# Extra dense products on TensorE in an attention and mixture-of-experts kernel

### Which function is being tuned?

```python
h = tok(x)                                            # [2, 2048, 256]
z = layernorm(h)
Q, K, V = z @ Wq + bq, z @ Wk + bk, z @ Wv + bv
scores = einsum('bsh,bswh->bsw', Q, K[window]) / sqrt(256)     # window: 2 left, 2 right
h = h + einsum('bsw,bswh->bsh', softmax(where(valid, scores, -inf)), V[window])
xf = layernorm(h).reshape(4096, 256)
topk_p, topk_i = top_k(softmax(xf @ router_w + router_b), 2)   # E = 8 experts
topk_p = topk_p / topk_p.sum(-1)
# tokens are ranked within their expert and placed in buf [8, 1280, 256]
hid = gelu(einsum('ecd,edf->ecf', buf, w1) + b1[:, None, :])   # exact gelu, 512 wide
eo = einsum('ecf,efd->ecd', hid, w2) + b2[:, None, :]
out = h + scatter_add(eo * topk_p)
```

### What was edited?

`keep_busy(n)` issues n matrix products of 16-bit data, 128 x 128 weights against 512 columns of w1s, into bank 0. Nothing reads the result; the next product that starts in bank 0 overwrites it. Four such products stand ahead of `turn_probs` in every group but the first, behind a wait for the first two score tiles of that group to be read out of bank 0 and for the first piece of w1s. Sixteen stand ahead of the first product of the first expert, behind a wait for the low rows of the last chunk to be sent.

```diff
+            def keep_busy(n):
+
+                for i in range(n):
+                    mm(bank[0][:, :], w1s[:, 0, 0, 0, 0:P], w1s[:, 0, 0, 0, :], start=True, stop=True)
+
             def turn_probs(g):
 
+                if g:
+                    pe.wait_ge(masked, TPG * g + 2)
+                    pe.wait_ge(stage_free, 1)
+                    keep_busy(4)
                 pe.wait_ge(probs_ready, 2 * (g + 1))
                 if g == 0:
                     pe.wait_ge(tabs_ready, 2)
...
             pe.wait_ge(stage_free, 2 * E)
+            pe.wait_ge(sent_low[len(CHUNKS) - 1], 16 * len(chunk_tiles(len(CHUNKS) - 1)))
+            keep_busy(16)
             for k in range(HALVES):
                 for j in range(2 * FT):
                     layer1(k, j)
```

### What does the profiler show before the change?

The page is one execution under the profiler, slowest core; times in us unless marked ns, Lnnn a source line. Parts: engine busy times, 40 slices in busy tenths (PEclk is TensorE's granted clock), DMA queues, the critical chain, the costliest instruction groups (busy, mean ns, idle before and its releaser), DMA issues.

```text
span 444.1 us, 7014 instructions
## 1 busy us (share of the span) xinstructions
PE 343.4 (77%) x2469; PEld 262.8 (59%) x2469; DVE 271.2 (61%) x793; ACT 216.9 (49%) x464; POOL 228.8 (52%) x167
## 2 busy tenths in 40 slices
PE   3069966898973875500679999999999999999980
PEld 3067424666752654300358888888888888888860
DVE  5822674358794676872256666766766677666750
ACT  3226877676673653530234555455545555455530
POOL 1034673400373572576726656564766656476662
PEclk9998995699697795555689999999999999999996
DMA  7919916996251340254957687676698776574452
GB/s 180 240 50 374 336 40 256 418 414 204 89 174 71 123 148 31 86 202 170 238 115 82 110 115 115 103 116 75 91 117 110 110 110 105 71 106 59 47 55 31
DMA packets 83495, 63.11 MB, mean 142 GB/s; under 512 B 56208, under 2 KB 77073, under 8 KB 82082
## 3 DMA queue, kind: packets, MB, share of 16 engines
q1 hardware_dynamic: 68868, 43.25, 34.9%
q0 software_dynamic: 14592, 19.41, 26.2%
HBM read 16.09 MB, written 36.06 MB: 117 GB/s over the span
## 4 chain that ended last, share of the span: by engine, by line
PE 58%; DVE 13%; issue 10%; ACT 7%; DMA 4%; another core or an unknown queue 3%; SPq 1%; POOL 1%; ACTq 0%; DVEq 0%
PE bank L1335 23%; PE bank L1323 22%; DMA reg_a<-inv_rows 2%; DMA con<-consts 2%; ACT reg_a L568 2%; PE bank L1118 2%; POOL out L494 1%; PE bank L1207 1%; PE bank L1216 1%; PE bank L1260 1%; PE bank L1262 1%; ACT reg_z L585 1%; PE bank L1248 1%; DVE reg_z L1005 1%
## 5 line engine op out<-in xcount | busy, mean ns | idle before, releaser
L494 POOL DMA_INDIRECT out<-reg_h,meta x80 | 128.3, 1604 | 85.1 <-DVE reg_h L1089 61.0
L1323 PE MATMUL bank<-reg_z,w1s 128*128 128x320 f16 x768 | 119.4, 303 | 17.7 <-DMA reg_z<-slot_rows 17.7
L1335 PE MATMUL bank<-w2s,reg_h 128*128 128x256 f16 x960 | 118.8, 274 | 4.2 <-DVE reg_h L1082 4.0
L1335 PEld LDWEIGHTS bank<-w2s,reg_h 128*128 128x128 f16 x960 | 94.3, 98 | 20.2 <-DVE reg_h L1082 4.3
L470 POOL DMA_INDIRECT slot_rows<-reg_z,slots x64 | 65.0, 1015 | 73.2 <-DVE slots L990 50.3
L1323 PEld LDWEIGHTS bank<-reg_z,w1s 128*128 128x128 f16 x768 | 76.1, 99 | 44.4 <-issue 17.7
L671 ACT ACTIVATE reg_a<-bank,b1s 128x320 f32<-128x320 f32 x128 | 67.4, 528 | 43.4 <-PE bank L1323 36.8
L1080 DVE TENSOR_SCALAR reg_h<-reg_a 128x320 f16<-128x320 f32 x128 | 44.7, 349 | 46.8 <-ACT reg_a L671 42.9
L682 ACT ACTIVATE reg_h<-bank,meta 128x256 f32<-128x256 f32 x80 | 37.9, 474 | 66.1 <-PE bank L1335 46.6
L1082 DVE SCALAR_TENSOR_TENSOR reg_h<-reg_a,reg_h 128x320 f16<-128x320 f32 x128 | 63.1, 493 | 4.4
L1089 DVE SCALAR_TENSOR_TENSOR reg_h<-reg_p,meta,reg_h 128x256 f32<-128x256 f32 x80 | 38.8, 484 | 33.1 <-ACT reg_h L682 30.7
(11 more groups left out here) (166 smaller groups left out, 385.7 us busy)
## 6 DMA issues: line engine op xcount, KB each, us to landing
slot_rows<-reg_z SPq DMA_DIRECT2D x8, 1360.0 KB, 10.5
reg_h<-w SPq DMA_DIRECT2D x12, 512.0 KB, 8.9
out<-reg_p SPq DMA_DIRECT2D x8, 512.0 KB
reg_w<-w SPq DMA_DIRECT2D x4, 512.0 KB, 10.4
reg_a<-inv_rows SPq DMA_DIRECT2D x8, 193.5 KB
out<-reg_z SPq DMA_DIRECT2D x1, 1280.0 KB, 17.1
out<-reg_h,meta POOLq DMA_INDIRECT x80
reg_a<-masks SPq DMA_DIRECT2D x1, 1056.0 KB, 12.4
```

What stands on the lines that cost most here:

```text
L494: nc.gpsimd.indirect_dma_start(out=out.rearrange("t p c -> (t p) c"), out_offset=bass.IndirectOffsetOnAxis(ap=meta[:, k, s, 0:1], axis=0), ...
L1323: last = mm(bank[n % 4][:, 0:CH], w1s[:, wp, e, kt, f * P:(f + 1) * P], xT[:, k % XB, 2 * xp + kt, c * CH:(c + 1) * CH], start=(kt == 0 an ...
L1335: last = mm(bank[4 + n % 4][:, 0:H], hT[:, k % 2, hp, f, s * P:(s + 1) * P], w2s[:, wp, e, f, :], start=(f == 0 and hp == 0 and wp == 0), ...
```

### What were the times without the change?

| what | before |
|---|---|
| median of 3 runs | 445.43 us (442.59 to 452.13) |
| profiled execution, its own time | 445.86 us |
| its span | 444.1 us |
| TensorE matmul, busy | 343.4 us (77%), 2469 instructions |
| VectorE busy | 271.2 us (61%) |
| ScalarE busy | 216.9 us (49%) |
| GpSimd busy | 228.8 us (52%) |

### What was expected?

The prediction named no single bound; it looked to TensorE's waits for rows and for the fourth gelu. From 445.4 us, +1.2 for attention and -1.0 at the first expert gave about 445.6 us, range 441.5 to 449.5.

### What happened to the run time?

Slower: a run takes 1.8% more time than it did.

| what | before | after |
|---|---|---|
| median | 442.78 us (10 runs) | 451.05 us (449.06 to 452.03, 10 runs) |
| ratio | | 1.0185, 95% interval 1.0158 to 1.0211 |
| profiled execution, its own time | 445.86 us | 450.40 us |
| its span | 444.1 us | 448.6 us |

The change makes the kernel slower by 1.85%, or 8.3 us by the medians. Ratios compare a kernel with the kernel before on the same chip and leave out executions more than 1.5% above the fastest of their own kernel, while medians and ranges have all of them.

The account below looks back on a forecast made before the run.

Parts of the forecast that it names:

- The expert's term: Ahead of the first expert: sixteen products end about 214.3 us, the 36 gain up to 2 us, half counted, -1 us.
- The turns' term: In attention, products ahead of the turns of probabilities delay first ranks and row scatters some 1 us: +1 to +1.5 us.
- The price of four at half clock: Ahead of a turn of probabilities, four products of 512 columns at 0.45 us each take 1.8 us, nearly all uncovered.
- The long wait ahead of the sixth group's mix: TensorE's 6.23 us wait before 142.48 us, for rows already sent; later delays mostly vanish in such waits, products not inside.

### Why was the prediction wrong?

**The main cause.** The sixteen dense products ahead of the first expert, with the wait in front of them, cost most of the 8.3 us. The products at the turns alone gave 441.37 us; adding the sixteen on the same chip gave 448.37 us, 7.0 us more by the medians and 4.0 us by the ratios to the kernel before (1.0113 and 1.0022). In its trace the second layer of the first expert starts 18.15 us after its rows' load is issued instead of 14.11 us. Of the 5.3 us between the two profiled executions 4.0 us lie in that stretch, 1.1 us ahead of it and 0.1 us behind it. What stands in that stretch is a wait for TensorE's signal: TensorE had issued the 30 products of the first five steps by 219.35 us, but ScalarE, whose gelus need nothing else up to the fourth, began the second gelu at 221.62 us and the next four at 225.15 us:

```profile
215.11 4.24 PE L1332 MATMUL bank<-reg_z,w1s 128*128 128x320 f16 x30
222.20 0.99 PE L1332 MATMUL bank<-reg_z,w1s 128*128 128x320 f16 x6 [2.85 <-issue]
227.38 2.74 PE L1344 MATMUL bank<-w2s,reg_h 128*128 128x256 f16 x12 [4.19 <-DVE reg_h L1082]
```

```profile
217.47 0.53 ACT L671 ACTIVATE reg_a<-bank,b1s 128x320 f32<-128x320 f32 x1
221.62 0.53 ACT L671 ACTIVATE reg_a<-bank,b1s 128x320 f32<-128x320 f32 x1 [3.62 <-remote]
225.15 1.78 ACT L671 ACTIVATE reg_a<-bank,b1s 128x320 f32<-128x320 f32 x4 [3.00 <-remote]
```

```profile
224.62 2.49 SPq L439 DMA_TRANSPOSE reg_z<-slot_rows  x1
```

These are the timelines of TensorE, ScalarE and SyncE, all of the whole change on that chip. The semaphore events in this trace have TensorE's signals for the second step at 221.60 us and for the third to sixth at 225.12 to 225.35 us, so it was the signal that was late, and ScalarE answered within 0.03 us. The gaps fall in the time in which the rows of the high side are still being scattered. SyncE issues the load of the third half expert when the last of them is sent, here at 224.62 us, and the fourth gelu started 1.0 us behind that, at 225.57 us. With the turns alone it started 3.0 us ahead of that (220.73 against 223.72 us). The DMA share was 1.26 from 216 to 218 us and 0.39 from 222 to 224 us, with the signals still held, so the amount of transfers alone does not explain them. No run moved or took away the scatters: that they hold the signals back is not shown.

**The expert's term had the wrong sign.** The prediction forecast +0.2 us for the whole change, and +8.3 us was measured. (It also started from 445.43 us, the median of three runs, where ten runs gave 442.78 us.) It said that the sixteen end about when the rows land, that the 36 products then gain up to 2 us at full clock, and counted 1 us as gain. The first part was near: the first layer followed them at 217.06 us where 214.3 us was said for their end, 6.35 us after the load's issue instead of 5.6 us, because they ran at half clock for longer than the first layer had before. The first layer did run at full clock (30 products in 4.24 us). The failed step is what was to follow from that, that the second layer would start at least as early as before. ScalarE's gap before the fourth gelu was seen in the trace before (4.37 us) and taken as a wait with a time of its own, which could at worst swallow the gain. But that wait has no fixed length: in the four kernels with products at the turns alone it was 2.1 to 3.3 us. In the changed kernel ScalarE waited 2.46 us ahead of the second gelu and 3.74 us ahead of the third, and the second layer started 18.37 us after the load's issue, against 16.37 us in the profiled execution before and 12.7 to 14.2 us in those four.

**Neither overrun nor early clock is needed for the loss.** With eight products in place of sixteen, ending 1.86 us before the first rows came, the kernel took 448.02 us against 448.37 us with sixteen; its first layer took 6.76 us, with half clock at first as in the kernel with the turns alone (6.84 us). The eight with no products at the turns are less clear: 446.37 us on another chip, ratio 1.0065 (0.9986 to 1.0144). So the loss comes without either of the two obvious explanations, that the products are late themselves or that they rush the first layer.

**The clock is a smaller loss, and not a new one.** In the changed kernel TensorE had idled 4.93 us ahead of the second layer, and the clock was 0.50 from 227 us on; its first twelve products took 2.74 us, against 1.49 us in a kernel with the turns alone, where the gap was 1.73 us and the clock stayed at 1.00. But in the repeat of that kernel the gap was 2.86 us and the twelve took 2.01 us, and in the kernel before it was 3.96 us and they took 2.74 us. From the start of the second layer to the end of the span it took 217.4 to 217.7 us in the three kernels in which it began at full clock and 218.9 to 220.0 us in all others, so this clock is worth some 1 to 3 us. The products bought full clock for the first layer (1.00 from 217 us on) and did not hold it past the idle stretch behind that. The Trainium skill, TensorE: Matmul & The Clock Gate, section Part 1, says that "the default state is throttled, and activity releases the throttle"; the trace agrees, both in the rise to 1.00 at 217 us and in the fall that follows the idle stretch.

**The turns' term fits what was measured, and so does nothing at all.** The prediction gave the products at the turns +1 to +1.5 us. Alone they gave 444.60 us (ratio 1.0025, interval 0.9982 to 1.0068) and again 441.37 us (ratio 1.0022, interval 0.9979 to 1.0066). The price of four at half clock, 1.8 us uncovered, was seen: in the changed kernel it took 3.25 us from the first ranks to the fourth group's turn instead of 1.55 us. It fell behind the first ranks, where the prediction had it ahead of them: they started at 107.91 us against 108.38 us before. The first scatter followed 10.2 us after the ranks instead of 8.5 us, and 9.4 us after them with the turns alone. The long wait ahead of the sixth group's mix did not fill up (8.73 us instead of 6.23 us), as was said; and the clock came back sooner in the fourth group, at 113.92 us, where the eight products of the mix took 1.17 us instead of 1.91 us. That the kernel hid this whole delay, and not only most of it, is not shown, as the intervals are wider than 1 us.

**What stays open.** Why TensorE's signals come so late after its products, and why later with the dense products in front, is not settled. The profile's records of products show their start and a modelled end, not when ScalarE is told. The Trainium skill, Perfetto Trace Analysis, section Summary: the profiler window per engine type, says that TensorE's end is estimated and that the semaphore's way is hidden from the profile. The traces agree in that ScalarE waits 3 us and more past the records' ends. In the changed kernel the signals of four steps came within 0.22 us, where one step takes 0.82 us to issue, so the products themselves must have been done; whether the write of the results or the signal is what is held up, the traces don't tell. The wait for the last low rows without any product behind it was not tried, so what the wait itself does is open as well. The kernel before showed in its profiled execution a gap of the same kind (16.37 us from load to second layer), so the products lengthen a delay that exists without them; how often the kernel before has it, one trace does not tell.

### What carries over to other kernels?

Products that nobody reads are not free where the engine waits for data: put ahead of a stage in which transfers are heavy and the first results pass through another engine at once, here eight of them cost about as much as sixteen, 6.65 and 7.0 us by the medians over the same kernel without them. Judge them by the start of the second stage behind them, not by the clock or the start of the first. And when a trace shows an idle stretch that nothing in it explains, treat its length as something that the change may move, in both directions, and widen the range by it.

### What was not expected of the hardware?

- TensorE's signals to ScalarE lagged the issue of its products by several us while loads and scatters ran. In the changed kernel the eighteenth product of the first layer was issued by about 219.6 us (217.06 us plus 18 times 0.14 us), and the gelu that waits for it started at 226.85 us, 0.02 us after the signal, in one burst with the three behind it.
- The same eight products ahead of the same load gave two first layers: 5.06 us with nearly full clock in the kernel without products at the turns, 6.76 us in the one with them and on another chip, where rows came 5.47 us instead of 4.32 us after the load's issue and the clock was still 0.50 in the window from 216 to 218 us.
- A delay of 0.8 to 1.7 us in front of 64 scatters, on the way to the first of them, left no difference in the total that ten runs could show.
